# Layer 0's windowed attention on VectorE: the order of its pieces in a two-layer transformer kernel

**Trace summary.** One profiled execution on the slowest core, in us unless ns is written; L12 is line 12 of the kernel. 1 busy time (PEld: TensorE's weight loads), 2 busy tenths in 40 slices (PEclk: granted clock), 3 DMA queues, 4 the chain that ended last, 5 costly groups with the idle time before them and its releaser, 6 DMA issues.

```text
span 627.2 us, 19724 instructions
## 1 busy us (share of the span) xinstructions
PE 511.4 (82%) x8006; PEld 351.2 (56%) x8006; DVE 444.8 (71%) x857; ACT 402.5 (64%) x1157; POOL 246.7 (39%) x258
## 2 busy tenths in 40 slices
PE   3969885789898878656689999679989999999872
PEld 2957664576776666545432223446656665666541
DVE  6688996221111269887779688898999999999980
ACT  1278993324324589754365678697888878887850
POOL 4337710000000078882340000543665666666633
PEclk9989997899999979876687899799999999999987
DMA  9511130034223021100046330000000000000000
GB/s 271 147 53 54 55 92 2 1 91 139 82 78 100 25 52 37 34 20 2 1 101 134 65 83 21 1 2 4 11 11 10 8 17 8 8 8 17 11 10 25
DMA packets 27422, 29.68 MB, mean 47 GB/s; under 512 B 4833, under 2 KB 19170, under 8 KB 27362
## 3 DMA queue, kind: packets, MB, share of 16 engines
q1 hardware_dynamic: 25314, 24.64, 14.9%
q0 software_dynamic: 2048, 4.20, 2.4%
HBM read 12.84 MB, written 9.70 MB: 36 GB/s over the span
## 4 chain that ended last, share of the span: by engine, by line
PE 53%; DVE 27%; issue 10%; ACT 6%; POOL 2%; DMA 1%; DVEq 0%; POOLq 0%; ACTq 0%
PE ps L879 11%; PE ps L952 7%; PE ps L856 7%; DVE MX L1493 5%; DVE BIG L1504 5%; PE ps L944 4%; DVE BIG L1445 4%; PE ps L988 3%; PE ps L764 3%; ACT BIG L1234 3%; PE ps L772 3%; DVE MX L1430 2%; PE ps L717 2%; PE ps L684 2%; PE ps L1006 2%
## 5 line engine op out<-in xcount | busy, mean ns | idle before, releaser
L1172 ACT ACTIVATE PRS<-ps,MX 128x32 f32<-128x32 f32 (+5 forms) x384 | 103.5, 429 | 17.2 <-DVE MX L1493 17.1
L1493 DVE TENSOR_REDUCE MX<-ps 128x4 f32<-128x512 f32 (+7 forms) x128 | 92.1, 738 | 15.6 <-PE ps L862 15.6
L856 PE MATMUL ps<-kz,qy 64*128 64x384 f32 (+7 forms) x512 | 86.3, 450 | 4.8 <-POOL qy L594 2.7
L526 POOL DMA_INDIRECT BIG<-y_rows,SLOT x32 | 30.8, 963 | 145.1 <-DMA y_rows<-GATES 136.4
L879 PE MATMUL ps<-BIG,Vbd 128*32 128x256 f32 (+7 forms) x1024 | 55.4, 294 | 16.8 <-DVE BIG L1504 16.8
L1234 ACT ACTIVATE BIG<-ps,b 128x336 f32<-128x336 f32 x64 | 33.0, 542 | 55.9 <-PE ps L944 54.3
L1556 DVE TENSOR_TENSOR GATES<-ps,b 112x384 f32<-112x384 f32 x16 | 8.9, 558 | 82.7 <-PE ps L952 82.7
L1504 DVE STREAM_TRANSPOSE BIG<-PRS 128x512 f32<-128x512 f32 (+2 forms) x96 | 61.2, 664 | 0.0
L1172 ACT ACTIVATE XNS<-ps,MX 128x256 f32<-128x256 f32 (+1 forms) x128 | 47.6, 518 | 15.7 <-DVE MX L1493 15.7
L856 PEld LDWEIGHTS ps<-kz,qy 64*128 64x128 f32 x512 | 41.7, 191 | 22.3 <-issue 15.0
L879 PE MATMUL ps<-BIG,cf 128*32 128x256 f32 (+7 forms) x1024 | 52.7, 291 | 0.0
(11 more groups left out here) (160 smaller groups left out, 1167.3 us busy)
## 6 DMA issues: line engine op xcount, KB each, us to landing
BIG<-BIG SPq DMA_DIRECT2D x48, 128.0 KB, 2.3
BIG<-in_L_ffn_W_dram SPq DMA_DIRECT2D x16, 256.0 KB, 3.7
xin_rows<-zeros SPq DMA_DIRECT2D x1, 2688.0 KB
BIG<-xin_rows SPq DMA_DIRECT2D x8, 336.0 KB, 4.9
y_rows<-GATES SPq DMA_DIRECT2D x8, 336.0 KB, 2.9
X<-in_L_attn_x_dram SPq DMA_DIRECT2D x4, 512.0 KB, 6.8
out_dram<-OB SPq DMA_DIRECT2D x16, 128.0 KB, 1.8
b<-in_L_ffn_b_dram SPq DMA_DIRECT2D x1, 512.0 KB, 4.7
```

The source lines that it names most:

```text
L856: pe.matmul(both, q, kz[r:r + 64, par, :, 0:kn], start=(at == 0), stop=False, skip_group_check=True, tile_position=(r, 0))
L1172: last = act.activation(PR1[slot][:, to:to + kn], PS[slot][:, i, src:src + kn], ACT.Exp, bias=MX1[:, slot, j, i, g:g + 1])
L1493: a = dve.tensor_reduce(MX1[:, slot, j, :, :], PS[slot][:, :, at:at + 2 * kn].rearrange("p i (g k) -> p i g k", g=2), AX.X, ALU.max, negat ...
```

**Old kernel.**

| what | value |
|---|---|
| time, median of 3 (lowest to highest) | 626.52 us (625.36 to 629.12) |
| profiled execution's own time | 629.03 us |
| its span | 627.2 us |
| granted TensorE clock, mean | 0.928 |
| PE busy | 511.4 us (82%) |
| DVE busy | 444.8 us (71%) |
| ACT busy | 402.5 us (64%) |
| POOL busy | 246.7 us (39%) |

**Task.**

```python
def _L0_attn_ref(x, W_qkv, W_out):        # 16 heads of 8, WINDOW = 32
    q, k, v = split(x @ W_qkv)
    scores = jnp.einsum('bhsd,bhtd->bhst', q, k) * SCALE
    scores = scores + _window_mask(S)[None, None]
    weights = jax.nn.softmax(scores, axis=-1)
    out = jnp.einsum('bhst,bhtd->bhsd', weights, v)
    return out.transpose(0, 2, 1, 3).reshape(B, S, D_MODEL) @ W_out
...
x = L0_attn_x
xn = _layernorm(x, axis=-1)
s = _L0_attn_ref(xn, L0_attn_W_qkv, L0_attn_W_out)
g = _silu(_L0_ffn_ref(xn, ...))           # routed experts, top 1 of 8
x = x + s * g
xn = _layernorm(x, axis=-1)
s = _L1_attn_ref(xn, ...)                 # causal, 16 heads of 8
g = _silu(_L1_ffn_ref(xn, ...))           # three cycles of a small coupling net
x = x + s * g
```

**Change tried.** In each step of layer 0's attention DVE does the second half's `shift` ahead of the first piece of `divide`. In the second pass the chunk's `normalise`, `gate` and `statistics` follow it, still ahead of that piece. The second piece of `divide` goes behind the transposition of the first half's probabilities. In the drain, `gate(6)` is moved from the start of the coupling net to the last step of the attention, `statistics(1, 6)` goes one place forward, and on POOL `product(7)` goes ahead of `inverse_root(1, 6)`. No operation is added or taken away.

```diff
@@ POOL
             inverse_root(1, 4)
             inverse_root(1, 5)
             add_gated(6)
+            product(7)
             inverse_root(1, 6)
-            product(7)
             add_gated(7)
             inverse_root(1, 7)
@@ DVE, windowed step
                     shift(n, par, 0)
                     largest(n, par, 1)
-                    if age:
-                        divide(A, n - 1, 1 - par, 0)
                     shift(n, par, 1)
-                    if age:
-                        divide(A, n - 1, 1 - par, 1)
-                    turn(n, par, 0)
                     c = n - HALF - 2
                     if begin and c >= 0:
                         if c >= 2:
                             normalise(1, c - 2)
                         gate(c)
                         if c >= 1:
                             statistics(1, c - 1)
+                    if age:
+                        divide(A, n - 1, 1 - par, 0)
+                    turn(n, par, 0)
+                    if age:
+                        divide(A, n - 1, 1 - par, 1)
                     if not left:
                         divide(A, n - 1, 1 - par, 2)
                         turn(n, par, 1)
                         divide(A, n - 1, 1 - par, 3)
                     if not left and begin:
                         statistics(1, 5)
+                        gate(6)
                         normalise(1, 4)
@@ DVE, start of the coupling net
                 if (step, p, k, s) == ("load", 1, 0, 1):
-                    gate(6)
+                    statistics(1, 6)
                 if (step, p, k, s) == ("load", 0, 1, 0):
-                    statistics(1, 6)
                     gate(7)
                 if (step, p, k, s) == ("load", 0, 1, 1):
                     normalise(1, 6)
```

**Forecast.** A loop of DVE and PE was taken to bound layer 0's attention; 4.5 us first pass, 10.4 late steps, 1 sequences 10 and 11, 2 drain make 17.9 us, less 1.5 for new waits: 610 us, range 604 to 618 us.

**Outcome.** Run time went down by 2.9%.

| what | before | after |
|---|---|---|
| time, median (lowest to highest, runs) | 625.94 us (624.28 to 629.12, 4) | 607.80 us (606.30 to 609.36, 4) |
| span of the profiled execution | 627.2 us | 607.6 us |
| PE busy | 511.4 us | 504.8 us |
| DVE busy | 444.8 us | 447.2 us |
| granted clock, mean | 0.928 | 0.942 |

The kernel is faster: the ratio is 0.9705, with a 95% interval from 0.9658 to 0.9751. Of all runs told here one counts as slow (622.74 us, with the new order in the second pass alone) and is left out of that kernel's numbers.

The account below looks back on a forecast made before the run.

Parts of the forecast that it names:

- the drain: End of the attention: DVE no longer waits 2.78 us for POOL's product of chunk 7; counted as 2 us.
- the mechanism of the steps: Layer 0's attention: moved work fills DVE's gap ahead of the sums' transposition, where it waits for PE; 17.9 us open.
- the late steps: Second pass from sequence 12 on: moved work fills DVE's waits of 2.2 to 2.7 us; four steps give 10.4 us.
- the first pass: First pass: DVE's 0.64 us gap closes, then ACT bounds the step; 0.5 us for some nine steps, 4.5 us.
- such waits: Deduction from the summed gain for new waits on ACT or POOL: 1.5 us.
- sequences 10 and 11: Second pass, sequences 10 and 11: counted as 1 us more gain.
- the way to no gain: Ahead of the sums' transposition: gate waits for POOL or ACT, holds both transpositions, PE starts values later; 629 us.

**Why the prediction came out as it did.**

The forecast was 610 us from 626.5 us, in a range of 604 to 618 us; it came to 607.8 us. The direction and the mechanism of the steps held. That the total came so close is in part luck. In the two profiled executions, 19.6 us apart, 4.8 us lie in the coupling net and go with TensorE's clock, for which the prediction had no term, and 0.9 us were there before the change acts; about 14 us are left for what it had put at 16.4 us. Within these, the late steps gave less than counted, two steps lost where a gain was counted, and the drain gave twice what was counted.

**The main cause.** In nearly every step of layer 0's attention VectorE stood still ahead of the transposition of the softmax sums, until TensorE had made the values of the sequence before: 0.6 to 0.8 us in short steps (1.4 us in the last of the first pass), 2.2 to 2.7 us in the four late steps of the second pass. The change puts the second subtraction (0.9 us), and in the second pass the chunk's normalisation, gate and statistics, into that gap. The idle time there fell from 24.5 to 7.8 us. The new order without the changes in the drain (the end of the attention and the start of the coupling net) took 12.7 us off, the main part of the 18.1 us. With the subtraction alone moved, the kernel took 8.4 us less, and gaps of 0.6 to 1.7 us were left in the late steps, which became 4.9 us shorter in the trace against 8.05 us with all of the gap filled. So the gain follows what is filled in.

**The four late steps.** These are the steps of sequences 12 to 15 in the second pass. The prediction counted the whole of their gaps, 10.4 us. The gaps closed, but the steps became only 8.05 us shorter (50.72 to 42.67 us). Two of VectorE's rows account for 2.2 of the 2.3 us between: 1.17 us of waiting for GpSimd's reciprocal roots ahead of the first normalisation, and 1.0 us by which a later normalisation grew (2.09 us instead of 1.07 us) as it came to lie beside GpSimd's product, at 289.08 for 1.27 us. The prediction had taken 1.5 us off for such waits.

**The term for sequences 10 and 11 was wrong.** The prediction gave them 1 us; they lost 1.0 us (18.63 to 19.63 us): the step of sequence 10 became 0.6 us shorter, that of 11 grew by 1.6 us. This is the very case that the prediction had named as the way to no gain, the chunk's work waiting for GpSimd and holding the transpositions behind it, but it outweighed the gain in sequence 11 only. The gate in the kernel before, then rows of VectorE and GpSimd from the changed kernel, both in the step of sequence 11:

```profile
251.69 0.65 DVE L1338 SCALAR_TENSOR_TENSOR XN<-XN,BIG 128x512 f32<-128x512 f32 x1
```

```profile
243.98 1.06 POOL L532 TENSOR_TENSOR BIG<-BIG,PROB 128x512 f32<-128x512 f32 x1
244.44 0.96 DVE L1437 TENSOR_TENSOR PRS<-ps,MX 128x768 f32<-128x768 f32 x1
245.12 1.27 POOL L539 TENSOR_TENSOR BIG<-BIG 128x512 f32<-128x512 f32 x1
245.31 1.62 DVE L1338 SCALAR_TENSOR_TENSOR XN<-XN,BIG 128x512 f32<-128x512 f32 x1
246.34 1.72 POOL L544 TENSOR_TENSOR X<-X,XN 128x512 f32<-128x512 f32 x1
248.10 0.87 DVE L1315 BATCH_NORM_STATS2 ST<-X 128x6 f32<-128x128 f32 x4 [1.17 <-POOL X L544]
...
249.30 0.42 DVE L1412 STREAM_TRANSPOSE DT<-ps 128x256 f32<-128x256 f32 x1
```

The gate takes 1.62 us instead of 0.65 us, and the statistics wait 1.17 us for GpSimd's sum, all ahead of the transposition. GpSimd has hardly a pause from its first fetch at 214.28 to 276 us; it is the limit there. With the work of the first two chunks put back behind the transposition, the step of sequence 11 became 1.4 us shorter and that of 12 1.4 us longer, and the kernel took 609.0 us, no better.

**The first pass.** The prediction took 0.5 us for each of some nine short steps, since ScalarE had only 0.52 us to give. The pass ended 4.2 us earlier, of which 0.9 us were there before the change acts, with TensorE's clock at 0.67 and 0.65 from 40 to 50 us in the kernel before and at 1.00 in the changed one. With the new order and the old drain, where the clock fell there too (0.66), the pass ended 4.0 us earlier, and this is the change's. A steady step went from 8.05 to 7.65 us, with VectorE busy 15.7 and ScalarE 15.6 of 16 us: the mechanism held. What the prediction passed over is that time won early need not arrive. With the new order in the first pass alone the kernel took 628.7 us, no gain at all: the lead was lost in the second pass, 4.4 us of it in two steps, where VectorE's wait for TensorE grew from 0.64 to 2.39 us as the clock fell to 0.50 and a normalisation took 3.27 us beside GpSimd's work. With the second pass's gaps closed the first pass was worth about 3 us: 3.4 us at the end of the second pass in the traces, 2.9 us in the medians (613.8 against 616.7 us, with intervals that overlap).

**The drain.** The prediction gave it 2 us, as TensorE was busy 16.9 of 20 us. It was mis-sized: the drain's changes alone took 4.6 us off (621.9 us), and in the changed kernel the lead grows by 4.05 us there. It is VectorE that sets the pace in this stretch. Its wait of 2.78 us for GpSimd's product of chunk 7 is gone, and so is one of 1.16 us for GpSimd's sum of chunk 6, which the prediction had not counted; together 3.94 us. In the kernel before that second wait is this row:

```profile
317.94 0.87 DVE L1315 BATCH_NORM_STATS2 ST<-X 128x6 f32<-128x128 f32 x4 [1.16 <-POOL X L544]
```

TensorE's busy share misled: from 325 to 330 us its granted clock was 0.66 in the kernel before, so part of the busy time was the same work drawn out. It did not set the length of the stretch, which was 22.6 us in the five kernels with the old drain and 18.6 us in the three with the new one, though in one of these three the clock fell to 0.71 there.

**The clock in the net was left out.** The prediction had no term behind the net's start, yet the lead of the profiled execution grows from 14.58 to 19.37 us in the net. In the kernel before, TensorE's granted clock is 0.50, its lower level of 1.2 GHz, from about 338.6 to 348.9 us while it is recorded as busy throughout; the changed kernel runs the net's cycles at 1.00, 2.4 GHz. Two rows of the kernel before (busy time and count of PE, PEld, DVE, ACT and POOL, then granted clock, DMA share and GB/s):

```profile
340.00:345.00 5.00, 5.00 (x9) 1.71 (x10) 3.69 (x9) 1.63 (x4) 0.00 (x0) 0.50 0.95 204
345.00:350.00 5.00, 5.00 (x10) 1.10 (x10) 2.24 (x6) 2.09 (x4) 0.00 (x0) 0.61 0.02 2
```

And of the changed kernel, with 17 matmuls where there were 9:

```profile
340.00:345.00 5.00, 5.00 (x17) 1.29 (x16) 4.02 (x9) 3.91 (x7) 0.00 (x0) 1.00 0.27 59
345.00:350.00 5.00, 5.00 (x15) 1.28 (x12) 4.64 (x9) 3.79 (x7) 0.00 (x0) 1.00 0.70 149
```

With the first pass's new order alone the dip stands just where it was before (0.50 and 0.61 in the same two stretches).

From the copy of the last chunks to the first gate behind the net it is 54.6 us in the kernel before and 49.8 us in the changed one; the other kernels' profiled executions lie at 49.8 (the new order without the drain), 52.5 (chunks 0 and 1 behind the transposition), 53.0 (the drain alone), and 54.5 to 54.6 us (the other three). So up to 4.8 us hang on whether this dip comes, and in the profiled executions it came in some kernels with the new order and not in others. What decides it is open, and it may come and go within one kernel: the four runs with the subtraction alone lie at 615.5 and 615.6 us with a mean clock of 0.946 and 0.944, and at 620.5 and 620.7 us with 0.932; the profiled one, with the dip, is of the second pair. Ahead of the dip, TensorE had waited 1.36 us for the last copy into the net, until 336.17 us, in the kernel before; but with the new order and the old drain it was busy only 3.71 of 5 us from 320 to 325 us, and no dip followed. How much of the 18.1 us in the medians is the clock can't be told from one profile of each kernel; the runs of one kernel alone spread by up to 7.7 us (613.5 to 621.2 us with the second pass's order alone). A hint is two runs at nearly the same mean clock, 623.7 us at 0.941 in the kernel before and 609.4 us at 0.942 in the changed one: 14.3 us apart, close to the 14 us that the traces leave without the clock.

**What to carry to other kernels.**

When an in-order engine waits for another at one place in each step, sum those waits, and move into the gap work that is ready and that nothing else needs later; the gain is about the length of the gap that is filled, less what the moved work runs into in its new place (here 8.05 us for 10.4 us of gap in the late steps). Check for each moved piece that its own inputs are there at the earlier time: work that waits on a third engine now holds up everything behind it, though where that third engine is the true limit its place makes no difference. Time won early need not arrive at the end: the shift changes what runs beside what in the stages behind. Here the first pass's 4.0 us came to nothing while the later gaps were open and to about 3 us with them closed, so measure an early gain with the later gaps closed.

**What the runs showed of the hardware.**

Some of VectorE's operations grow when GpSimd computes beside them. The gate, which reads two SBUF tensors, took 0.65 to 0.69 us alone; begun at 245.31, 0.19 us behind a GpSimd product of 1.27 us, it took 1.62 us, and GpSimd's sum that began at 246.34 during the gate took 1.72 us instead of 1.27 us. The Trainium skill (SBUF — State Buffer, Who interferes with whom) says that VectorE and GpSimd share a pair of SBUF ports, and that the one that comes second is blocked until the first is through. The trace agrees: the product ends at 246.39, and the gate 0.54 us behind it, about its own length. The four pieces of a normalisation, each of which reads its tile and two columns, took 1.07 us alone, 1.56 to 2.09 us beside one GpSimd multiplication, and 3.27 us beside two; beside one of GpSimd's fetches (at 268.21 us in the changed kernel) they took 1.12 us.

TensorE's granted clock can be 0.50 for some 10 us in which its rows show it busy throughout, and the same work in the net then takes up to 4.8 us longer. Other low stretches of the kernel before follow a time with little work on TensorE: 0.67 and 0.65 from 40 to 50 us, where it was busy 1.49 of the first 5 us, and 0.66 from 325 to 330 us, behind a wait of 2.07 us.
